# Decoder stack on eight cores: attention scores as pairs of 64-row matmuls, three score banks, maximum subtracted on VectorE in half of the groups

**Profiler page.** The page is one execution under the profiler, slowest core; times in us unless marked ns, Lnnn a source line. Parts: engine busy times, 40 slices in busy tenths (PEclk is TensorE's granted clock), DMA queues, the critical chain, the costliest instruction groups (busy, mean ns, idle before and its releaser), DMA issues.

```text
span 227.8 us, 4552 instructions; the slowest of 8 cores (221.3 to 227.8 us)
## 1 busy us (share of the span) xinstructions
PE 208.1 (91%) x1494; PEld 154.3 (68%) x1494; DVE 142.0 (62%) x372; ACT 138.4 (61%) x413; POOL 84.8 (37%) x111
## 2 busy tenths in 40 slices
PE   8994999999999999898879968899999999989881
PEld 8873566557775559866867858788967656558670
DVE  0094455457226472567489787896756746889983
ACT  2014778767879897362557644554665899963550
POOL 5053039635284300141225441445399290202001
PEclk9997999999999999999999979999999999999997
DMA  3989999800041001920000000000003200000001
GB/s 80 238 232 308 305 297 315 212 0 1 3 131 58 0 0 55 419 86 0 0 1 3 0 0 0 3 0 1 3 1 105 105 0 3 1 0 3 1 0 46
DMA packets 9366, 17.18 MB, mean 75 GB/s; under 512 B 4256, under 2 KB 6560, under 8 KB 8320
## 3 DMA queue, kind: packets, MB, share of 16 engines
q1 hardware_dynamic: 9344, 16.90, 24.3%
HBM read 16.64 MB, written 0.26 MB: 74 GB/s over the span
## 4 chain that ended last, share of the span: by engine, by line
PE 71%; DVE 18%; issue 6%; ACT 2%; POOL 2%; POOLq 0%; DVEq 0%
PE bank L565 15%; PE bank L576 9%; PE bank L651 5%; PE bank L606 4%; PE bank L460 4%; PE bank L711 3%; DVE kdiag L1070 3%; PE bank L536 3%; PE bank L596 3%; PE bank L669 2%; PE bank L562 2%; PE bank L481 2%; PE bank L713 2%; PE bank L744 2%; PE bank L629 2%
## 5 line engine op out<-in xcount | busy, mean ns | idle before, releaser
L859 ACT ACTIVATE probs<-bank,row_max 128x128 f32<-128x128 f32 x192 | 58.5, 383 | 14.3 <-DVE row_max L1076 14.0
L1076 DVE TENSOR_REDUCE row_max<-bank 128x4 f32<-128x512 f32 x48 | 33.0, 688 | 29.9 <-PE bank L565 29.6
L867 ACT COPY probsT<-bank 128x256 f32<-128x256 f32 x96 | 34.8, 387 | 15.2 <-PE bank L576 11.3
L565 PE MATMUL bank<-kdiag,qkT 128*128 128x512 f32 x80 | 42.2, 611 | 0.0
L576 PEld LDWEIGHTS bank<-ident,probs 128*128 128x128 f32 x192 | 24.1, 143 | 21.4 <-issue 9.8
L576 PE MATMUL bank<-ident,probs 128*128 128x128 f32 x192 | 34.4, 283 | 3.0 <-ACT probs L859 3.0
L1406 POOL TENSOR_TENSOR rs<-var,minus_half 128x1 f32<-128x1 f32 x12 | 7.0, 581 | 69.2 <-DVE var L1151 69.1
L1391 POOL TENSOR_TENSOR kdiag<-qkT,cross_mask 128x512 f32<-128x512 f32 x32 | 32.5, 1039 | 0.4 <-ACT qkT L824 0.4
L460 PE MATMUL bank<-ones 128*128 128x128 f32 x152 | 22.0, 301 | 1.0 <-POOL ones L1337 1.0
L460 PEld LDWEIGHTS bank<-ones 128*128 128x128 f32 x152 | 21.0, 215 | 2.0 <-POOL ones L1337 1.0
L1423 POOL TENSOR_TENSOR kdiag<-kdiag 128x512 f32<-128x512 f32 x8 | 11.4, 1422 | 18.1 <-issue 7.6
(11 more groups left out here) (203 smaller groups left out, 395.8 us busy)
## 6 DMA issues: line engine op xcount, KB each, us to landing
raw<-in_lat_o SPq DMA_DIRECT2D x1, 2048.0 KB, 19.8
w_lora_w<-in_lora_w SPq DMA_DIRECT2D x1, 1280.0 KB, 20.8
raw<-in_lat_kv SPq DMA_DIRECT2D x1, 1024.0 KB, 9.4
w_lora_w<-in_lat_q SPq DMA_DIRECT2D x1, 1024.0 KB, 13.4
w_lora_w<-in_lora_w SPq DMA_DIRECT2D x1, 1024.0 KB, 4.8
raw<-in_bit_gate SPq DMA_DIRECT2D x1, 1024.0 KB, 6.5
raw<-in_bit_val SPq DMA_DIRECT2D x1, 1024.0 KB, 8.6
raw<-in_bit_out SPq DMA_DIRECT2D x1, 1024.0 KB, 10.6
```

Source lines behind the costliest of these rows:

```text
L565: mm = pe.matmul(sbank[:, :], qkT[:, s, g * 2 // ph.groups, :], kdiag[:, s, HG * g:HG * (g + 1), :].rearrange("p h t -> p (h t)"), start=n ...
L859: nc.scalar.activation(probs[:, g % 2, j, :], s_bank[g % 2][:, j * T:(j + 1) * T], ACT.Exp, bias=row_max[:, g % 2, j:j + 1]).then_inc(sem[ ...
L867: nc.scalar.copy(probsT[:, g % 2, 2 * half:2 * half + 2, :].rearrange("p h t -> p (h t)"), pT_bank[half][:, 0:2 * T]).then_inc(sem["pT_sb" ...
L1076: V.tensor_reduce(row_max[:, g % 2, :], s_bank[g % 2][:, :].rearrange("p (h t) -> p h t", h=HG), AX_X, ALU.max, negate=True).then_inc(sem[ ...
```

**Starting point.**

| | before |
|---|---|
| time, median of 3 | 229.52 us |
| profiled execution, its own time | 229.61 us |
| span of the slowest core in it | 227.8 us |
| spans of all cores | 221.3 to 227.8 us |
| granted TensorE clock of the slowest core | 0.979 |
| PE (TensorE matmul) busy | 208.1 us, 91% |
| PEld (weight load) busy | 154.3 us, 68% |
| DVE (VectorE) busy | 142.0 us, 62% |
| ACT (ScalarE) busy | 138.4 us, 61% |
| POOL (GpSimd) busy | 84.8 us, 37% |
| chain that ended last | PE 71%, DVE 18%, issue 6%, ACT 2% |

**Reference program.**

```python
x = LN(x + self_attention(x))            # 16 heads of 16, causal
x = LN(x + cross_attention(x, ctx))      # 32 heads of 8, rotary by position, 128 keys
x = LN(x + lora_mixture(x))              # 8 experts, top 2, 256 -> 1024 -> 256
x = LN(x + latent_attention(x))          # 16 heads, latent width 64, rotary, causal
x = LN(x + cross_attention(x, ctx))      # as above, other weights
x = LN(x + bit_linear_ffn(x))            # ternary weights, 256 -> 1024 -> 256

# every attention, for each head:
scores = q @ k.T * scale                 # 128 x 128
probs  = softmax(scores)                 # exp(scores - row maximum) / row sum
out    = probs @ v
```

**Modification.**

- The keys of one pair of groups lie in one `kdiag` block of 512 columns: rows 0 to 63 hold one group's, rows 64 to 127 the other's. GpSimd makes one such block for each pair: 20 in place of 40.
- The scores of a pair are two matmuls of 64 rows each, on the two halves of the rows, into two banks (`S_pair`). Each still has 128 output rows and 512 columns. Latent attention keeps its own form of scores.
- The score banks are three, in rotation; the transposes have one bank. All four transposes of a group go into it, and one copy of 128x512 takes them out; the next group's transposes wait for that copy.
- In groups 1, 3, 5, 7 of both cross-attentions and 1, 3 of self-attention (20 of the 48 groups) VectorE adds the negated maximum to the 128x512 scores and writes them to SBUF (`M`), and ScalarE takes one exponential of 128x512 there, in place of four from the bank. The score bank of such a group is free after `M`.
- All four `ORDERS` are new. The warm matmuls (matmuls on a tile of ones whose result is not used) are 62 in place of 76.
- A wait is added in `zT_step` on VectorE.

```diff
@@ -45,6 +45,10 @@
 ROUND = 1.5 * 2.0 ** 23
 
 
+S_BANKS = 3
+SHIFTED = {0: (1, 3), 1: (1, 3, 5, 7), 4: (1, 3, 5, 7)}
+
+
 class Phase:
 
 
@@ -55,6 +59,7 @@
         self.together = CROSS_SLOTS if kind == "cross" else 1
         self.turns = -(-self.groups // self.together)
         self.layer = index // 3
+        self.shifted = SHIFTED.get(index, ())
         self.base, self.per, self.totals = {}, {}, totals
 
     def signals(self, **per_sequence):
@@ ORDERS["PE"], self-attention and the start of the first cross-attention @@
-        "a.warm11 a.xT a.warm13 a.qk a.warm3 a.qkT a.warm7 a.S0 a.v a.warm1 a.PT0 b.xT a.PT1 a.S1 b.qk a.S2 a.PT2 "
-        "b.qkT a.PT3 a.S3 b.v a.PV0 a.PV1 a.PT4 a.PT5 b.S0 a.PO0 a.PT6 a.PT7 a.PO1 c.kx b.S1 a.PV2 a.PV3 a.PO2 "
-        "a.PO3 b.PT0 b.PT1 c.kT a.oT0 b.S2 a.y c.v b.PT2 b.PV0 b.S3 b.PT3 c.xT b.PO0 b.PT4 b.PT5 c.q b.PV1 b.PT6 "
-        "b.PO1 b.PV2 b.PT7 c.qT b.PV3 b.PO2 c.S0 b.PO3 c.S1 d.kx c.PT0 b.oT0 c.PT1 c.S2 c.PT2 c.S3 c.PT3 b.y c.S4 "
...
+        "a.warm11 a.xT a.warm3 a.qk a.warm4 a.qkT a.warm4 a.v a.S0 b.xT a.warm2 b.qk a.PT0 a.S1 b.qkT a.PT1 a.PV0 "
+        "b.v a.PO0 a.PV1 a.PT2 b.S0 a.PT3 a.PO1 c.kx a.PV2 a.PV3 a.PO2 a.PO3 a.oT0 c.kT a.y b.PT0 c.v b.S1 c.xT "
+        "b.PT1 c.q b.PV0 b.PV1 b.PT2 b.PO0 c.qT b.PO1 b.PT3 c.S0 b.PV2 b.PV3 b.PO2 b.PO3 d.kx c.PT0 c.S1 b.oT0 "
+        "c.PT1 d.kT b.y c.PV0 c.PV1 c.PT2 c.S2 c.PV2 d.v c.PT3 c.prep0 d.xT c.PT4 c.S3 c.PV3 c.PV4 d.q c.PT5 "
...
@@ -180,10 +177,10 @@
         ph.signals(xb_ready=1, y_ps=1, z_ready=1, stats=2, var=1, rstd=1, xn_ready=1)
         if ph.kind in ("self", "cross", "latent"):
             rounds = ph.heads * ph.dv // 512 or 1
-            ph.signals(xT_ps=1, xT_sb=1, s_ps=G, row_max=G, p_exp=HG * G, pT_ps=2 * G, pT_sb=2 * G, pv_ps=G,
+            ph.signals(xT_ps=1, xT_sb=1, s_ps=G, row_max=G, p_exp=HG * G, pT_ps=G, pT_sb=G, s_sub=len(ph.shifted), pv_ps=G,
                        rec=ph.turns, o_norm=ph.turns, oT_ps=rounds, oT_sb=rounds)
         if ph.kind in ("self", "cross"):
-            ph.signals(v_ps=1, v_sb=1, ov_sb=ph.turns, po_ps=ph.turns, qk_ps=1, qk_sb=1, qkT_ps=1, qkT_sb=1, k_diag=G)
+            ph.signals(v_ps=1, v_sb=1, ov_sb=ph.turns, po_ps=ph.turns, qk_ps=1, qk_sb=1, qkT_ps=1, qkT_sb=1, k_diag=G // 2)
         if ph.kind == "cross":
             ph.signals(qk_read=3, kx_ps=1, kx_read=3, kx_sb=1, kT_ps=1, kT_sb=1)
         if ph.kind == "latent":
@@ -206,6 +203,28 @@
         before, t = (ph, s - 1) if s else (phases[ph.index - 1], NB - 1)
         return [(sem[name], before.at(name, t)) for name in FRONT_READ[before.kind]]
 
+    def slot(ph, s, g):
+
+        return (ph.at("s_ps", s, g) - 1) % S_BANKS
+
+    def s_bank(ph, s, g):
+
+        return bank[slot(ph, s, g)]
+
+    def scores_read(ph, s, g):
+
+        if ph.at("s_ps", s, g) <= 0:
+            return None
+        while g < 0:
+            if s:
+                s -= 1
+            else:
+                ph, s = [p for p in phases[0:ph.index] if p.groups][-1], NB - 1
+            g += ph.groups
+        if g in ph.shifted:
+            return sem["s_sub"], ph.at("s_sub", s, ph.shifted.index(g))
+        return sem["p_exp"], ph.at("p_exp", s, HG * g + HG - 1)
+
     def v_of(s):
 
         heads = v_cross[:, s, HEAD_0:HEAD_0 + HEAD_W * (CROSS_H - 1) + OVW]
@@ -221,15 +240,15 @@
 
 
         bank = [ctx.enter_context(nc.psum_tensor(f"bank{i}", [128, 512], F32)) for i in range(8)]
-        s_bank, pT_bank, pv_bank = bank[0:2], bank[2:4], bank[4:6]
+        pT_bank, pv_bank = bank[3], bank[4:6]
         front, back = bank[6], bank[7]
 
 
...
-        self_mask = sb("self_mask", [128, 2 * HG])
-        cross_mask = sb("cross_mask", [128, 4 * HG])
+        self_mask = sb("self_mask", [128, HG])
+        cross_mask = sb("cross_mask", [128, 2 * HG])
         lat_cos = sb("lat_cos", [T, 2 * 32])
         lat_sin = sb("lat_sin", [T, 2 * 32])
         descend = sb("descend", [T, E])
@@ -257,7 +276,7 @@
         rot_b = sb("rot_b", [T, NB, 4, 128])
         qkT = sb("qkT", [128, NB, 4, T])
         kdiag = sb("kdiag", [128, NB, CROSS_H, T])
-        row_max = sb("row_max", [T, 2, HG])
+        row_max = sb("row_max", [T, S_BANKS, HG])
         probs = sb("probs", [T, 2, HG, T])
         probsT = sb("probsT", [T, 2, HG, T])
         rec = sb("rec", [T, 2, CROSS_SLOTS * HG])
@@ -537,44 +556,48 @@
                                        start=True, stop=True)
                     mm.then_inc(sem["q_ps"], 1)
 
-                def S(s, g, ph=ph):
-
-
-                    sbank = s_bank[g % 2]
-                    if ph.kind == "latent" and s == 0 and g < 2:
+                def S_latent(s, g, ph=ph):
+                    sbank = s_bank(ph, s, g)
+                    if s == 0 and g < 2:
 
                         pe.wait_ge(sem["h1"], lora.at("h1", NB - 1))
-
-                    if ph.at("p_exp", s, HG * (g - 2) + HG - 1) > 0:
-                        pe.wait_ge(sem["p_exp"], ph.at("p_exp", s, HG * (g - 2) + HG - 1))
-                    if ph.kind == "latent":
-                        pe.wait_ge(sem["q_rot"], ph.at("q_rot", s, g))
-                    else:
-                        pe.wait_ge(sem["qkT_sb"], ph.at("qkT_sb", s))
-                        pe.wait_ge(sem["k_diag"], ph.at("k_diag", s, g))
+                    pe.wait_ge(*scores_read(ph, s, g - S_BANKS))
+                    pe.wait_ge(sem["q_rot"], ph.at("q_rot", s, g))
+                    pe.matmul(sbank[:, :], identb[:, :], causal[:, :, :].rearrange("p h t -> p (h t)"),
+                              start=True, stop=False)
+                    for j in range(HG):
+                        mm = pe.matmul(sbank[:, j * T:(j + 1) * T], qT[s][:, HG * g + j, :], kT[:, s, :],
+                                       start=False, stop=(j == HG - 1))
+                    mm.then_inc(sem["s_ps"], 1)
+
+                def S_pair(s, p, ph=ph):
+
+                    pair = (2 * p, 2 * p + 1)
+                    for g in pair:
+                        if scores_read(ph, s, g - S_BANKS):
+                            pe.wait_ge(*scores_read(ph, s, g - S_BANKS))
+                    pe.wait_ge(sem["qkT_sb"], ph.at("qkT_sb", s))
+                    pe.wait_ge(sem["k_diag"], ph.at("k_diag", s, p))
                     if ph.causal:
-                        if g == 0 and s == 0 and ph.index == 0:
+                        if p == 0 and s == 0 and ph.index == 0:
                             pe.wait_ge(masks_in, 16 * len(MASK_TILES))
-                        pe.matmul(sbank[:, :], identb[:, :], causal[:, :, :].rearrange("p h t -> p (h t)"),
-                                  start=True, stop=False)
-                    if ph.kind == "latent":
-                        for j in range(HG):
-                            mm = pe.matmul(sbank[:, j * T:(j + 1) * T], qT[s][:, HG * g + j, :], kT[:, s, :],
-                                           start=False, stop=(j == HG - 1))
-                    else:
-                        mm = pe.matmul(sbank[:, :], qkT[:, s, g * 2 // ph.groups, :],
-                                       kdiag[:, s, HG * g:HG * (g + 1), :].rearrange("p h t -> p (h t)"),
-                                       start=not ph.causal, stop=True)
-                    mm.then_inc(sem["s_ps"], 1)
-
-                def PT(s, k, ph=ph):
-                    g, half = divmod(k, 2)
-                    if ph.at("pT_sb", s, k - 2) > 0:
-                        pe.wait_ge(sem["pT_sb"], ph.at("pT_sb", s, k - 2))
-                    for j in (2 * half, 2 * half + 1):
-                        pe.wait_ge(sem["p_exp"], ph.at("p_exp", s, HG * g + j))
-                        mm = pe.transpose(pT_bank[half][:, j % 2 * T:(j % 2 + 1) * T], probs[:, g % 2, j, :],
-                                          ident[:, :])
+                        for g in pair:
+                            pe.matmul(s_bank(ph, s, g)[:, :], identb[:, :],
+                                      causal[:, :, :].rearrange("p h t -> p (h t)"), start=True, stop=False)
+                    for g in pair:
+                        rows = slice(g % 2 * 64, g % 2 * 64 + 64)
+                        keys = kdiag[rows, s, HG * p:HG * (p + 1), :]
+                        pe.matmul(s_bank(ph, s, g)[:, :], qkT[rows, s, g * 2 // ph.groups, :],
+                                  keys.rearrange("p h t -> p (h t)"), start=not ph.causal,
+                                  stop=True).then_inc(sem["s_ps"], 1)
+
+                def PT(s, g, ph=ph):
+                    if ph.at("pT_sb", s, g - 1) > 0:
+                        pe.wait_ge(sem["pT_sb"], ph.at("pT_sb", s, g - 1))
+                    for j in range(HG):
+                        if j % 2 == 0:
+                            pe.wait_ge(sem["p_exp"], ph.at("p_exp", s, HG * g + j + 1))
+                        mm = pe.transpose(pT_bank[:, j * T:(j + 1) * T], probs[:, g % 2, j, :], ident[:, :])
                     mm.then_inc(sem["pT_ps"], 1)
 
                 def PV(s, g, ph=ph):
```

(73 more changed lines are left out.)

**Forecast.** The prediction took TensorE to set the pace, with ScalarE close behind and relieved too. A gain of 0.33 us for each of 40 groups, 13 us in all, led to 216.5 us, range 210 to 224.

**Outcome.** Run time went down by 4.7%.

The changed kernel takes 218.78 us (median of 4), the kernel before 229.52 us; the ratio is 0.953, 95% interval 0.947 to 0.959, so about 10.7 us less. The forecast was 216.5 us, range 210 to 224. Now and then the cores of one die run at a lower granted clock and the execution takes longer; times and ratios leave those executions out.

The account below looks back on a forecast made before the run.

Parts of the forecast that it names:

- A pair costs what one matmul cost: Score matmuls: two row halves run side by side, a pair costing one matmul's 1.06 us; 21 us of TensorE work go.
- ScalarE must be relieved as well: Second cross-attention: ScalarE, busy 13.93 of 15 us, must be relieved for TensorE's gain to count; it loses 19 us.
- 0.33 us a group over 40 groups, 13 us: Counted gain per group, out of at most 0.53 us, because two loops keep part; 13 us in all.
- The start stays as it is: The start (loads), like the mixture, latent attention and the end chain, was taken to stay unchanged.
- The two loops at 1.6 us a group: Single-bank transposes with their copy, and scores by pairs: each about 1.6 us a group, right at TensorE's new pace.
- The rival, halves one after the other with waits of 0.1 us a group, 232 us: Score matmuls: TensorE keeps its 42 us, single bank and VectorE's 14 us add waits; about 232 us; slower given 0.04.

**Why the forecast time held and its parts did not.**

The main cause of the measured gain is that the two 64-row score matmuls of a pair run side by side on TensorE. With both matmuls put back to 128 rows and everything else left as changed, the kernel took 228.34 us, 9.6 us more than the changed kernel and a ratio of 0.998 to the kernel before. That level hides two things: a collision at the start of the kernel is gone with the rest of the change (4.9 us on the last core), and the rest loses 4.0 us again later.

Most numbers below are read at one mark, the first output matmul of self-attention of sequence 1, at about 45 us of the 220; both cross-attentions lie behind it.

- **A pair costs what one matmul cost: right.** The forecast was 1.06 us and 21 us of TensorE work saved; the trace after shows 20 pairs in 22.6 us, 1.13 us each, 19.6 us saved. The Trainium skill, "TensorE: Matmul & The Clock Gate", section "Part 3: Packing small matmuls — row/col tiling", says that matmuls on distinct groups of rows run concurrently; the trace agrees, 80 records of 0.64 us on average in 22.6 us.
- **ScalarE must be relieved as well: not borne out.** The forecast read 13.93 us of ScalarE work in a 15 us stretch as the next limit and took 19 us off it; its busy time fell by 13.3 us (138.4 to 125.1). With the subtraction on VectorE and the wide exponentials undone the kernel took 218.82 us, the same as with them, at 133.3 us of ScalarE work, 5.1 us below the kernel before (the wider copies stayed in; they were not undone). That ScalarE is busy 93% of a stretch while TensorE sets the pace did not mean that it would cap the gain. The subtraction of the maximum on VectorE, named in the change, was worth under 1 us.
- **0.33 us a group over 40 groups, 13 us: the size that missed.** From the mark to the end, where the 32 cross-attention groups lie, only 3.8 us were won (174.2 to 170.4 us on the best core), 0.12 us a group. The halves did give 7.9 us there: with the scores on 128 rows the best core needed 178.3 us. But the rest of the change cost 4.0 (178.3 beside 174.3 before it), and the forecast had no such term. The two cross-attentions by themselves read 4.4 us (41.5 to 37.1) and 1.2 us (34.8 to 33.6) between output steps, but with the new lists steps of neighbouring blocks crossed these marks: 2.7 us of the mixture's matmuls left the first of these stretches for the next one, which grew by 2.8 us. The sum to the end is the safer number.
- **The start stays as it is: wrong, and it filled the gap.** On the slowest core 7.3 us of the gain lie ahead of the mark, in the start and self-attention (51.39 to 44.12 us). Part is 4 self-attention pairs, about 3 us; part is new. In the kernel before, on four of the eight cores, three key blocks of GpSimd in a row made VectorE's small angle steps 0.96 us long in place of 0.17, the first row maximum stood behind them, TensorE idled 2.2 to 3.0 us and then ran at a granted clock of 0.57 to 0.60. Those cores reached the mark 4 us later than the other four. After the change a sequence has two self-attention key blocks in place of four, in other places of the lists, and on the slowest core the first row maximum starts 3.3 us earlier. With the key blocks computed twice the kernel took 223.64 us, 4.9 us more, so GpSimd's work, of which the forecast only said that it halves, is part of the gain: 1.8 us of the 4.9 lie behind the mark, when the angle steps are long done, and 3.1 on the last core ahead of it, where VectorE held up and keys that come later were not separated. The share of the new lists at the start stays open too, since no run had the old lists' start with the new rest.
- **The two loops at 1.6 us a group: banks matter, the pace is not shown.** The wait for score banks is real: with two of them the kernel took 224.94 us, 6.2 more, and TensorE's matmuls stood idle 5.6 us ahead of the pairs. With three they idled 0.6 us there, so this loop was hardly felt in the changed kernel. The loop through the single transposes' bank was not felt either: a second transposes' bank beside two score banks gave 225.41 us. It could not be tried beside three score banks, as all eight banks are in use. What keeps TensorE at 13.15 busy us of 15 there is not shown.
- **What went against the gain.** The 4.0 us that the rest of the change costs behind the mark are measured; which part of it costs them is not. The third bank and the halved key blocks save time, and undoing the subtraction on VectorE saved none. What is left are the new lists, the single transposes' bank beside three score banks, and the coupling of a pair, which needs two banks at once. How dear the coupling can be shows in the pairs put alone into the kernel before, with its two score banks and its lists: 256.27 us, 12% slower, although TensorE's score work fell to 25.4 us; TensorE stood waiting for the exponentials to free the banks. With the new lists, the third bank and the rest of the change around them the same pairs run at 218.78 us.
- **The rival, halves one after the other with waits of 0.1 us a group, 232 us** (229.5 and 0.1 us for 40 groups would be 233.5)**:** its condition did not come about. Made to happen, with 128 rows in both matmuls, the kernel took 228.34 us. The waits it priced are about there, 4.0 us behind the mark; what it did not see is the gain at the start, 4.9 us, which made up for them.

That the time fell so near the forecast is luck: two errors cancelled. Behind the mark 3.8 us came where over 10 were counted, and ahead of it 7 where under 3 were counted.

**What to carry to other kernels.**

Two small-contraction matmuls placed on the two halves of the rows cost about one; but a pair takes two output banks at once, so plan the banks and the order of the lists with it: the same pairs ran at 256 us in a kernel with two banks and lists not made for them, at 225 with two banks and at 219 with three in the kernel made for them. Before counting on the relief of the second busiest engine, undo that part alone. And compare all cores at one early mark: when they differ there, the start holds a collision that a change elsewhere may remove or bring.

**What the runs showed of the hardware that was not expected.**

- VectorE's angle steps, small and from SBUF to SBUF, ended only with GpSimd's operation: 0.17 us alone, 0.96 to 1.04 us while a key block of 1.04 us was written. A row maximum that reads PSUM took 0.68 us beside GpSimd work as well (it began at 16.61 us on a core where GpSimd ran key blocks from 16.61 to 19.65 us). The Trainium skill, "SBUF — State Buffer", section "SBUF: two separate sides", says that VectorE and GpSimd share a port pair as an exclusive lock, held for the whole instruction; of VectorE's operations it names those in a 2-port mode and those with two inputs in SBUF. The trace agrees with the lock: each long step ends within 0.1 us of the end of a GpSimd operation.
- Waits of TensorE of 2.2 to 3.0 us at the start were followed by a granted clock of 0.57 to 0.60 over 20 to 24 us on all four cores that had them; the four without kept 1.00. It cost them 1.4 us up to the mark.
- The exponential of 128x512 took 0.64 us from SBUF to SBUF, where the forecast took 0.59 from a copy of that size out of a bank.
